# Attention outputs normalised in feature order instead of by two transposes, in a fused attention and feed-forward kernel

### Which function is being tuned?

```python
h = _layernorm(x) * (1 + ca) + sa
q, k, v = proj(Wq), proj(Wk), proj(Wv)      # 16 heads, 16 values each
scores = (q @ k.T) / sqrt(8), -inf above the diagonal
out = softmax(scores) @ v
x = x + ga * (out @ Wo)
h = _layernorm(x) * (1 + cb) + sb
x_prev = h shifted by one token
r = sigmoid((mu_r * h + (1 - mu_r) * x_prev) @ W_r.T)
k = (mu_k * h + (1 - mu_k) * x_prev) @ W_k.T
x = x + gb * r * (square(relu(k)) @ W_v.T)
```

### What was edited?

The ones column is interleaved with the values, so that in `po` the values and the sum of a head stand in alternate rows: even groups have the values in the even rows, odd groups in the odd rows. Two groups share one tile `out_t[:, 0 or 1]`: the even group is copied straight into it, the odd group goes to `out_t[:, 2]`, from where a DMA moves its 64 rows of values into the odd rows. The sums of both groups go by DMA to `denoms`, spread over 128 partitions by 32 columns; VectorE inverts them once for a pair of groups, a DMA writes the inverses to DRAM, another reads them back, repeated for the 16 rows of each head, into `inv_rows`, and GpSimd multiplies the pair's outputs with them into `o_feat`, which the output weights (their rows reordered to match on the host) take directly. The transposes, the reciprocal and multiply per group, the transposes `OB0` and `OB1` and their copies are gone, except for the last sequence's last pair of groups, which is still transposed. One spare bank becomes a third bank of the ring for the transposed scores. The gates are spread over the partitions by a transpose, a small store and a load in place of 16 matmuls, four copies and a copy on GpSimd. The slot tables are new throughout.

```diff
-ST, SQ = 2, 3
+ST, SQ, SPARE = 3, 3, 1
...
 LAG = 24
-MT_AT = 16
-SHIFT_AT = 15
+MT_AT = 17
+SHIFT_AT = 19
 PV_BLOCKS = ((0,), (1,), (2, 3))
-PV_AT = (36, 40, 44)
-CHAIN_AT = 10
-MASK_AT = (31, 35, 36, 40)
+PV_AT = (38, 41, 44)
+CHAIN_AT = 11
+MASK_AT = (30, 32, 37, 39)
 COPY_AT = 44
-OT_AT = 47
+MOVE_AT = 46
 
 PE_AT = {
-    "HT": (-45,), "Q0": (-42, -38), "K0": (-32, -30), "Q1": (-23, -21), "K1": (-10, -9), "V0": (7, 10),
-    "V1": (30, 34), "OB0": (63,), "OB1": (90,), "WO": (93, 94, 94, 98), "H2T": (110,), "KT": (116, 117),
-    "R": (123, 127), "KV": (135, 137),
+    "HT": (-44,), "Q0": (-37, -36), "K0": (-29, -28), "Q1": (-22, -20), "K1": (-10, -9), "V0": (5, 9),
+    "V1": (35, 36), "WO": (98, 98, 98, 98), "H2T": (111,), "KT": (119, 119), "R": (126, 129), "KV": (138, 139),
 }
 ACT_AT = {
-    "HT": -44, "Q0": -38, "Q0_mid": -36, "K0": -30, "K0_mid": -26, "Q1": -21, "Q1_mid": -20, "K1": -9,
...
+    "K1": -8, "inv0": 61, "inv1": 85, "x1": 98, "stats1_a": 100, "stats1_b": 100, "aggr1": 100, "norm1_a": 106,
+    "norm1_b": 107, "mix_k": 115, "mix_r": 122, "KV": 139,
 }
 POOL_AT = {
-    "std": -54, "std1": 101, "Q0": -36, "K0": -24, "Q1": -20, "K1": -3, "wo": 53, "wv": 84, "square": 122,
-    "y": 136,
+    "std": -57, "std1": 102, "Q0": -31, "K0": -28, "Q1": -18, "K1": -2, "wo": 62, "D0": 68, "D1": 92, "wv": 87,
+    "square": 119, "y": 142,
 }
 SP_AT = {
-    "x": -90, "save_Q0": -25, "save_K0": -20, "save_Q1": -12, "stack_0": -11, "save_K1": 1, "stack_1": -1,
-    "stack_2": 10, "stack_3": 24, "x_res": 57, "store": 136,
+    "inv_0": 61, "rows_0": 63, "inv_1": 87, "rows_1": 93, "x": -88, "save_Q0": -25, "save_K0": -17,
+    "save_Q1": -12, "stack_0": -6, "save_K1": -2, "stack_1": -3, "stack_2": 11, "stack_3": 25, "x_res": 59,
+    "store": 148,
 }
...
+GATE_AT = 16
+GATE_SAVE_AT = 13
+GATE_LOAD_AT = 27
+
+MIX_AT = 31
...
-        v_ones = sb("v_ones", [P, TT, HEADS, VW])
+        v_ones = sb("v_ones", [P, TT, HEADS * HD, 2])
+        v_cols = v_ones[:, :, :, :].rearrange("p t c i -> p t (c i)")
...
-        out_t = sb("out_t", [P, N])
-        o_tok = sb("o_tok", [P, TT, HEADS * HD])
+        out_t = sb("out_t", [P, 3, N])
+        denoms = sb("denoms", [P, 2, HD])
+        inv = sb("inv", [P, 2, HD])
+        inv_rows = sb("inv_rows", [P, N])
+        o_tok = sb("o_tok", [P, TT, GH, HD, 2])
+        denom_inv = sb("denom_inv", [P, 2, TT, GH])
         o_feat = sb("o_feat", [P, 2, N])
...
-        spare = [ctx.enter_context(nc.psum_tensor(f"spare{i}", [P, N], F32)) for i in range(2)]
+        spare = [ctx.enter_context(nc.psum_tensor(f"spare{i}", [P, N], F32)) for i in range(SPARE)]
 
         scratch = nc.dram_tensor("stacks_dram", [2, 2, 2, len(Q_PARTS), 2, HD, GH, N], BF16).ap()
+
+        gates_dram = nc.dram_tensor("gates_dram", [2 * B, C], F32).ap()
+        inv_dram = nc.dram_tensor("inv_dram", [2, 2, GH, N], F32).ap()
...
-        START_BANK = {"HT": spare[0], "Q0": spare[1], "K0": sq_bank[0], "Q1": st_bank[0], "K1": sq_bank[1]}
+        START_BANK = {"HT": spare[0], "Q0": st_bank[2], "K0": sq_bank[0], "Q1": st_bank[0], "K1": sq_bank[1]}
         cond_bank, gate_bank = st_bank[1], po_bank
 
-        turn_bank, ob_bank, wo_bank = (sq_bank[(len(sq_seq) + i) % SQ] for i in range(3))
-        po_of = (po_bank, spare[spare_no["KV", B - 2] % 2])
-        wo_of = kv_of = (wo_bank, po_bank)
-        kt_of = st_bank
-        r_of = (ob_bank, po_of[1])
+        turn_bank, even_bank = sq_bank[len(sq_seq) % SQ], sq_bank[(len(sq_seq) + 2) % SQ]
+        ob_bank = even_bank
+        po_of = (po_bank, sq_bank[(len(sq_seq) + 1) % SQ])
+        wo_of = (st_bank[2], po_bank)
+        kv_of = (even_bank, po_bank)
+        kt_of = st_bank[0:2]
...
+            def move_pair(gg):
+
+
+
+                n, e = gg // 2, gg % 2
+                sp.wait_ge(out_t_ready, gg + 1)
+                if e == 0:
+                    sp.wait_ge(inv_done, n)
+                else:
+                    sp.wait_ge(denoms_moved, 16 * (2 * n + 1))
+                    sp.dma_start(out_t[1:P:2, n % 2, :], out_t[1:P:2, 2, :]).then_inc(values_moved, 16)
+                sp.dma_start(denoms[:, e, :], out_t[1 - e:P:VW, (2 if e else n % 2), :].rearrange("h (c j) -> h c j", j=HD)
+                             ).then_inc(denoms_moved, 16)
+
+            def save_inv(n):
+                sp.wait_ge(inv_done, n + 1)
+                if n >= 2:
+                    sp.wait_ge(rows_moved, 32 * (n - 1))
+                for e in range(2):
+                    sp.dma_start(inv_dram[n % 2, e].rearrange("h (c j) -> (h c) j", j=HD), inv[:, e, :]
+                                 ).then_inc(inv_saved, 16)
+
+            def load_inv(n):
+                sp.wait_ge(inv_saved, 32 * (n + 1))
+                sp.wait_ge(pair_done, n)
+                for e in range(2):
+                    sp.dma_start(inv_rows[e:P:2, :], inv_dram[n % 2, e].unsqueeze(1).to_broadcast([GH, HD, N])
+                                 ).then_inc(rows_moved, 16)
+
+            def save_gates():
+                sp.wait_ge(s_gate_rows, 1)
+                sp.dma_start(gates_dram, gate_rows[:, :]).then_inc(s_gates_saved, 16)
+
+            def load_gates():
+
+                sp.wait_ge(s_gates_saved, 16)
+                sp.dma_start(gates[:, :, :, :].rearrange("p b i c -> p (b i) c"),
+                             gates_dram.unsqueeze(0).to_broadcast([P, 2 * B, C])).then_inc(s_gates, 16)
...
-            def out_turn(gg):
-                n = sq_seq["OT", gg]
-                pe.wait_ge(out_t_ready, gg + 1)
-                pe.wait_ge(sq_read, n - SQ + 1)
-                for i in range(TT):
-                    last = nc.tensor.transpose(sq_bank[n % SQ][:, i * P:(i + 1) * P], out_t[:, i * P:(i + 1) * P],
-                                               ident_f[:, :])
-                last.then_inc(sq_ready, 1)
+            def values_of(pg, kb, h):
+
+                at = (pg * GH + h) * VW - pg % 2
...
                     for h in range(GH):
-                        last = nc.tensor.matmul(po_bank[h * VW:(h + 1) * VW, kb * P:N],
-                                                lhsT=v_ones[:, kb, pg * GH + h, :],
+                        last = nc.tensor.matmul(po_bank[h * VW:(h + 1) * VW, kb * P:N], lhsT=values_of(pg, kb, h),
                                                 rhs=probs[:, gg % 2, h, KB[kb]:KB[kb + 1]],
...
-                before, bb = spare_seq[n - 2] if n >= 2 else ("Q0", 0)
+                before, bb = spare_seq[n - SPARE] if n >= SPARE else ("HT", 0)
                 if before == "gate":
-                    pe.wait_ge(s_gates, bb + 1)
...
-                        last = nc.tensor.transpose(ps[:, i * P:(i + 1) * P],
-                                                   o_tok[:, i, half * P:(half + 1) * P], ident_f[:, :])
                 elif u == "WO":
                     if piece == 0:
-                        pe.wait_ge(read["OB0"], b + 1)
-                        pe.wait_ge(read["OB1"], b + 1)
+                        pe.wait_ge(pair_done, 2 * (b + 1))
                         pe.wait_ge(wo_gated_done, b + 1)
                     for i in tiles:
                         for a in range(2):
@@ -668,34 +727,42 @@
...
-            def gate_unit(n):
-                if n == 0:
-                    pe.wait_ge(s_gate_T, 1)
-                spare_bank_free("gate", n)
-                for i in range(4):
-                    last = nc.tensor.matmul(bank_of("gate", n)[:, i * C:(i + 1) * C], lhsT=gate_wide[:, 4 * n + i, :],
-                                            rhs=ident_f[:, :], start=True, stop=True)
-                last.then_inc(s_gate_units, 1)
+            def gate_unit():
+                pe.wait_ge(s_gate_half, 1)
+                spare_bank_free("gate", 0)
+                nc.tensor.transpose(bank_of("gate", 0)[0:2 * B, 0:C], gate_T[:, :, :].rearrange("p b i -> p (b i)"),
+                                    ident_f[:, :]).then_inc(s_gate_unit, 1)
+
...
-                    act.wait_ge(sq_ready, sq_seq["OT", gg - 1] + 1)
                 act.wait_ge(po_ready, gg + 1)
-                nc.scalar.copy(out_t[:, :], po_bank[:, :]).then_inc(out_t_ready, 1)
+                if gg % 2:
+                    act.wait_ge(values_moved, 16 * (gg // 2))
+                    act.wait_ge(denoms_moved, 32 * (gg // 2))
+                elif gg >= 4:
+                    act.wait_ge(pair_done, gg // 2 - 1)
+                nc.scalar.copy(out_t[:, 2 if gg % 2 else gg // 2 % 2, :], po_bank[:, :]).then_inc(out_t_ready, 1)
...
                     if b > 0:
                         act.wait_ge(po_ready, STEPS * (b - 1) + 2 * half + 2)
-                    nc.scalar.copy(v_ones[:, :, half * hh:(half + 1) * hh, 0:HD],
-                                   ps[:, :].rearrange("p (t h d) -> p t h d", t=TT, d=HD)).then_inc(read[u], 1)
-                elif u in ("OB0", "OB1"):
-                    if b > 0:
-                        act.wait_ge(ready["WO"], b)
```

(173 more changed lines are left out.)

151 lines of the change are left out of this document (70 added, 81 removed).

### What does the profiler show before the change?

The page is one execution under the profiler, slowest core; times in us unless marked ns, Lnnn a source line. Parts: engine busy times, 40 slices in busy tenths (PEclk is TensorE's granted clock), DMA queues, the critical chain, the costliest instruction groups (busy, mean ns, idle before and its releaser), DMA issues. The chain is left out here.

```text
span 417.7 us, 9420 instructions
## 1 busy us (share of the span) xinstructions
PE 386.4 (93%) x2988; PEld 228.6 (55%) x2988; DVE 344.8 (83%) x1368; ACT 283.2 (68%) x595; POOL 206.5 (49%) x408
## 2 busy tenths in 40 slices
PE   8776999999999999999999999999999989998975
PEld 5343744555545655566556555556556645544644
DVE  2696599899989899889988898989988898876344
ACT  2422686877688767877688767876797768765523
POOL 4752355454555474375546456346446544455330
PEclk9985899999999999999999999999999999999997
DMA  4885345444533644363544454364346343210000
GB/s 162 123 208 184 129 144 193 156 157 156 177 123 131 207 149 149 130 212 104 200 153 158 148 166 141 130 205 155 121 136 220 108 152 104 77 28 26 2 27 26
DMA packets 47148, 57.22 MB, mean 137 GB/s; under 512 B 4283, under 2 KB 40875, under 8 KB 47099
## 3 DMA queue, kind: packets, MB, share of 16 engines
q1 hardware_dynamic: 46347, 55.90, 41.3%
q10 hardware_dynamic: 592, 0.39, 0.6%
q0 software_dynamic: 160, 0.33, 0.4%
HBM read 28.91 MB, written 25.69 MB: 131 GB/s over the span
## 5 line engine op out<-in xcount | busy, mean ns | idle before, releaser
L1019 DVE CUSTOM_DVE_ANT_0 sq<-sq,causal 128x256 f32<-128x256 f32 (+3 forms) x512 | 237.3, 516 | 30.4 <-PE sq L525 29.5
L800 ACT ACTIVATE probs<-st 128x384 f32<-128x384 f32 (+1 forms) x384 | 193.2, 529 | 80.6 <-PE st L492 77.3
L525 PE MATMUL sq<-k_stack,q_stack 96*128 96x256 bf16 (+3 forms) x512 | 135.1, 307 | 11.1 <-DVE max_row L1019 4.4
L492 PE MATMUL st<-q_stack,k_stack 99*128 99x128 bf16 (+3 forms) x512 | 132.9, 302 | 2.5 <-ACT probs L800 2.1
L525 PEld LDWEIGHTS sq<-k_stack,q_stack 96*128 96x128 bf16 x512 | 47.0, 99 | 80.1 <-DVE max_row L1019 35.6
L549 PE MATMUL po<-probs,v_ones 128*32 128x512 f32 (+1 forms) x992 | 86.0, 442 | 0.9 <-POOL probs L1310 0.5
L1310 POOL TENSOR_SCALAR_AFFINE_SELECT probs<-probs 128x512 f32<-128x512 f32 x128 | 79.3, 639 | 10.2 <-ACT probs L800 10.2
L1019 DVE DVE_READ_ACCUMULATOR2_ANT max_row<- 128x1 f32 x512 | 71.9, 140 | 0.0
L492 PEld LDWEIGHTS st<-q_stack,k_stack 99*128 99x128 bf16 x512 | 48.5, 98 | 23.8 <-ACT probs L800 9.3
L1295 POOL TENSOR_SCALAR shift<-max_row 128x16 bf16<-128x16 f32 x32 | 8.3, 259 | 103.4 <-DVE max_row L1019 103.4
L1322 POOL TENSOR_TENSOR parts<-rest,parts 128x512 bf16<-128x512 f32 x30 | 34.7, 1158 | 9.6 <-ACT parts L863 9.6
(11 more groups left out here) (146 smaller groups left out, 436.1 us busy)
## 6 DMA issues: line engine op xcount, KB each, us to landing
stacks_dram<-parts SPq DMA_DIRECT2D x30, 384.0 KB, 3.1
q_stack<-stacks_dram SPq DMA_DIRECT2D x30, 384.0 KB
k_stack<-stacks_dram SPq DMA_DIRECT2D x30, 384.0 KB
stacks_dram<-parts SPq DMA_DIRECT2D x30, 256.0 KB, 3.4
stacks_dram<-parts SPq DMA_DIRECT2D x30, 128.0 KB, 4.4
x_res<-in_x_dram SPq DMA_DIRECT2D x8, 256.0 KB, 5.0
x_in<-in_x_dram SPq DMA_DIRECT2D x7, 256.0 KB, 5.1
out_dram<-y SPq DMA_DIRECT2D x7, 256.0 KB, 2.3
```

The lines of the kernel that those rows point to most:

```text
L492: last = nc.tensor.matmul(st_bank[n % ST][:, at:at + N - kb * P], lhsT=k_stack[0:SHIFTED, pg, h, kb * P:(kb + 1) * P], rhs=q_stack[0:SHIFT ...
L525: last = nc.tensor.matmul(sq_bank[n % SQ][:, at:end], lhsT=q_stack[0:STACK, g, h, qb * P:(qb + 1) * P], rhs=k_stack[0:STACK, g, h, 0:(qb + ...
L800: nc.scalar.activation(probs[:, gg % 2, h, lo:hi], st_bank[n % ST][:, 0:hi - lo], ACT.Exp, scale=SCALE).then_inc(st_read, 1)
L1019: last = nc.vector.tensor_tensor_reduce(out=row, in0=row, in1=causal[:, N - (qb + 1) * P:N], scale=1.0, scalar=LOWEST, op0=ALU.add, op1=AL ...
```

### How fast was the old version?

| | us |
|---|---|
| median of 3 runs | 419.7 (418.6 to 420.48) |
| the profiled execution's own time | 419.42 |
| its span | 417.7 |
| TensorE matmuls busy | 386.4 (93%) |
| VectorE busy | 344.8 (83%) |
| ScalarE busy | 283.2 (68%) |
| GpSimd busy | 206.5 (49%) |
| DMA, share of 16 engines' span, main queue | 41.3% |

### What was predicted before the run?

TensorE (97% busy) and VectorE (92%) together were taken to bound the steady part; VectorE losing about 22 us net at an unchanged 92% gave 419.7 - 23 = 397 us, 8 times in 10 between 386 and 410 us.

### What happened to the run time?

The edit cost 16.0% of the run time.

The changed kernel took 487.85 us (median of 4 runs, 485.38 to 488.34) against 419.22 us for the kernel before: 1.160 times as long, with a 95% interval of 1.157 to 1.164. The profiled execution has a span of 486.2 us against 417.7 us, and its mean granted TensorE clock is 0.88 against 0.974.

A forecast was written before the change was run, and what follows sets the result against it.

The forecast's parts named there:

- The failed step: DMA chain of the inverses (move, invert, store, load): claimed to lie beside the path unless the output-weights product waits for it.
- The rival: Strongest way to a slower kernel: waits of some 0.35 us for about 90 units, 31 us, ending at 428 us; slower had 0.10.
- the single spare bank: With one spare bank each unit waits until the last one's result is read; one of two ways to about 428 us.
- GpSimd waits in order for late inverses: GpSimd's in-order wait holds up the masks behind it; the other of two ways to about 428 us.
- The saving: Steady part: VectorE loses about 22 us net and TensorE 33 us, so the time falls by about 22 to 24 us.
- 26 us that leave: VectorE's reciprocals and multiplies, 7.8 and 13.2 us, with 3.9 and 1.1 us of idle.
- 4 us of new reciprocals: What comes on VectorE: 15 reciprocals of about 0.25 us each.
- its 92%: VectorE's busy share over 200 us of the steady part, assumed kept after the change.
- TensorE's 33 us: Output transposes, 18.9 us busy and 5.3 us idle ahead, and second transposes, 9.1 us, all leaving TensorE.
- The start and the end change little: Claim that the run outside its steady part stays nearly the same; no size given.
- the price of a product on GpSimd: 15 products on GpSimd at 1.16 us for a 128x512 tensor operation, 17 us, on an engine idle nearly half the time.

### Why was the prediction wrong?

It forecast 397 us (386 to 410) and faster; measured were 487.85 us, against 419.22 us before.

**The failed step: the DMA chain "lies beside the path as long as the product with the output weights does not wait for it".** That looked at one consumer. The chain (the sums of the softmax are moved, inverted, stored to DRAM and loaded again as rows) is on the path by two other ways, since SyncE and GpSimd take their work in order. SyncE stops at the load of the inverses until their store has landed, 39.7 us in all, up to 5.9 us at a time. The 8 KB stores landed 5.3 to 6.4 us after their issue where 768 KB of stack loads had gone out some 3 us before them, and 1.5 to 3.0 us after it elsewhere. The load of the next group's shifts stands behind that stop, and TensorE waits for it (32.5 us), and then runs several microseconds at half clock. GpSimd stops at the product until the rows have landed (84 us of idle), and the chain that makes the shifts stands behind the product.

With store and load of the inverses left out and all else as changed, the kernel took 425.46 us: they, with the waits for them, are the main cause, 62.4 of the 68.6 us lost. Between the profiled executions of these two kernels, 64.6 us apart, TensorE's waits for shifts and key stacks fell from 49.8 to 5.3 us, and its matmuls (2,777 and 2,776) were busy for 382.5 us in place of 403.0, at a mean clock of 0.95 in place of 0.88: the loss is about two thirds standing still and one third the same work at a lower clock. With the transfers kept but nobody waiting for them to land the kernel took 446.36 us, so 41.5 us is waiting in order for their landing; the other 20.9 us are the transfers in the queue and SyncE's wait for the inverses before it stores them, which no run parts. GpSimd's wait alone, taken away, gave 10.9 us. With the shifts' load ahead of the inverses' load, so that it did not stand behind that stop, the kernel took 520.45 us: the same edit put a load of shifts ahead of the second store of inverses of each sequence, which then waited for the shifts' source, and GpSimd waited longer for the rows.

**The rival was named in part.** The prediction put the slower outcome at 428 us, from the single spare bank or from "GpSimd waits in order for late inverses". The second is half of the mechanism. It was priced by 0.35 us for each of 90 units, where the changed kernel's trace has two stops in most sequences, of about 4 us and 2.5 us, each with a stretch at half clock behind it. The spare bank is not the main cause: it stays in the run that took 425.46 us.

**The saving was mis-sized, too.** VectorE was to lose 22 us net (26 us that leave, 4 us of new reciprocals) and to keep its 92%. Of the 26 us 5.0 were idle time ahead of the instructions, which is no work; the other 21.0 us left, but for one group that is still transposed, and the new reciprocals took 5.2 us and not 4, so some 15 us were to be had. VectorE's busy time fell from 344.8 to 330.8 us in the changed kernel, and to 339.9 us in the one without the inverses' store and load. One sequence, from its first row maximum to that of the next, in the kernel before, in the changed one, and in the one without the inverses' store and load (windows; the third busy time is VectorE's):

```profile
199.40:245.10 45.70, 44.39 (x362) 26.60 (x361) 41.99 (x171) 35.28 (x75) 24.76 (x49) 1.00 0.48 158
```

```profile
223.60:278.50 54.90, 46.24 (x338) 24.45 (x337) 40.08 (x164) 33.56 (x73) 28.00 (x50) 0.90 0.44 148
```

```profile
200.00:245.10 45.10, 42.99 (x336) 23.66 (x336) 42.02 (x163) 33.21 (x72) 28.06 (x50) 1.00 0.50 166
```

VectorE's work for a sequence fell from 41.99 to 40.08 us, 1.9 us, some 15 us in eight sequences. The groups' busy times overlap those of their neighbours (in this sequence of the kernel before they add up to some 55 us within the 41.99), so what a group shows is not all gained when it goes. In this sequence without the stops even the 1.9 us are gone, 42.02 us: the four normalising instructions of its first layer norm meet GpSimd's product and the two operations behind it (timeline of the kernel without the inverses' store and load):

```profile
195.50 1.27 POOL L1391 TENSOR_TENSOR o_feat<-out_t,fixed_rows 128x512 f32<-128x512 f32 x1
...
195.86 3.62 DVE L1069 TENSOR_SCALAR x_norm<-x_in,mean_var,rstd 128x128 f32<-128x128 f32 x4
...
196.73 1.27 POOL L1420 TENSOR_TENSOR y<-rkv,x 128x512 f32<-128x512 f32 x1
...
197.96 1.15 POOL L1382 TENSOR_TENSOR parts<-rest,parts 128x512 bf16<-128x512 f32 x1
```

They take 3.62 us. In the changed kernel, where GpSimd stands still at that time, the group of these four has 1.1 us busy; in the kernel before, where one GpSimd operation of over 1 us met them, it had 2.1 us (groups by line of one sequence, changed and before):

```profile
L1071 DVE TENSOR_SCALAR x_norm<-x_in,mean_var,rstd 128x128 f32<-128x128 f32 x4 | 1.1, 341 | 0.0
```

```profile
L1004 DVE TENSOR_SCALAR x_norm<-x_in,mean_var,rstd 128x128 f32<-128x128 f32 x4 | 2.1, 594 | 0.0
```

In the whole run this group was busy for 13.9 us before, 7.8 us in the changed kernel and 19.5 us without the store and load. So the sequence took 45.1 us in place of 45.7. Of TensorE's 33 us 5.3 were idle time, too, and its busy time for the sequence fell only from 44.39 to 42.99 us. VectorE, busy for 42.02 of 45.10 us, left little room, and so did TensorE; which of them held the sequence was not tried.

**"The start and the end change little" failed as well.** Windows up to the first row maximum, from there to the last one, and the rest, before and without the inverses' store and load:

```profile
0.00:20.30 20.30, 15.90 (x67) 9.07 (x67) 9.55 (x40) 6.89 (x11) 12.37 (x27) 1.00 0.64 143
20.30:377.30 357.00, 339.52 (x2673) 199.26 (x2674) 317.04 (x1277) 259.62 (x547) 180.62 (x357) 0.98 0.46 150
377.30:417.70 40.40, 30.96 (x250) 20.26 (x248) 18.17 (x54) 16.66 (x37) 13.56 (x25) 0.95 0.07 21
```

```profile
0.00:23.20 23.20, 19.00 (x67) 11.21 (x67) 9.52 (x40) 6.88 (x11) 12.58 (x28) 1.00 0.54 127
23.20:371.80 348.60, 327.79 (x2467) 177.26 (x2467) 312.50 (x1234) 243.97 (x530) 201.66 (x371) 0.96 0.50 161
371.80:421.60 49.80, 35.70 (x245) 23.13 (x243) 17.89 (x49) 16.67 (x37) 14.93 (x26) 0.83 0.08 25
```

The middle is 8.4 us shorter, the start 2.9 us and the end 9.4 us longer. In the changed kernel itself the start took 24.2 us and the end 49.4 us. In the end TensorE is busy 4.7 us longer, with 245 matmuls in place of 250, at a clock of 0.83 in place of 0.95; the new tables put the feed-forward units of the last sequence but one later (the last at slot 120 in place of 110), which would do this, but that was not tried by itself. The sum, 3.9 us, is what is left over the kernel before in these two profiled executions.

What held: the instructions that leave and come, their counts, and, nearly, the price of a product on GpSimd, 1.27 us against the 1.16 us assumed.

### What carries over to other kernels?

When work moves from a busy engine to a chain of transfers, follow the chain in each queue that waits for it, not only to the consumer of its result: an engine that waits in order holds everything behind it, here the shifts that TensorE needs. Price a small store or load by what goes out ahead of it in its queue, and give the chain that many slots. Of an instruction that leaves the busiest engine count its busy time and not the idle time ahead of it, and of that only what does not overlap its neighbours; then look at what the remaining instructions meet on the engine that the work was moved to. When one number of a schedule moves an instruction in every group, check each place that it moves.

### What did the runs show of the hardware?

VectorE's normalising instruction on 128x128 float32 from and to SBUF took 0.33 to 0.35 us where GpSimd was idle, and 1.00, 1.31 and 1.19 us where each of the three GpSimd operations in the timeline above (1.27, 1.27 and 1.15 us) ran: it ends about 0.1 us after the operation of GpSimd ends. The Trainium skill (SBUF — State Buffer, "SBUF: two separate sides") says that for a VectorE instruction in a two-port mode or with two SBUF inputs the port pair that it shares with GpSimd is an exclusive lock: whichever starts first has it for the whole instruction, and the other fully blocks. The trace agrees, though it does not show in which mode these instructions ran.

The trace records 5 updates of the semaphore for each load of inverse rows (4 heads outermost), 7 for each load of stacks (6 blocks outermost), 4 for one of shifts (3 parts outermost), and 16 for a store of inverses (128 partitions). The Trainium skill (DMA: Bandwidth & Descriptors, "Why a DMA increments its semaphore by 16 and not by 1") says that such a DMA runs on the largest number of engines, up to 16, that divides the slowest dimension of both its sides, that these are the lowest-numbered ones, and that only these post an update of their own while the rest comes at once. By that rule the counts are that number plus one, or 16 where all engines take part, and the trace agrees. By that rule inverse rows, stacks and shifts would also crowd on the same few engines, which could be part of why a store that goes out behind stack loads lands late; no run here shows which engines a transfer used, and another form of the load was not tried.
